# A decoder layer on one core: the causal mask added in array quarters, and the experts' cross-pair products and duplicate search moved

## The diff under test

It has four parts. In `scores` the mask product of each of the four banks is split into two on quarters of the array: 64 rows of the identity give 64 query rows of the mask, and the second half of the queries leaves out the first 64 keys; banks whose rows lie in different halves of the array follow each other. A no-operation is put between the wait and the first mask product. In the experts, `across` moves from the end of a step to behind the next step's first layer. `inner_doubles` moves behind the second gate (`silu(1)`), `cross_doubles` behind the fourth, and GpSimd's wait for the indices moves behind two more fetches.

```
             def scores(pairs):
                 maps = [(j, q) for j, h in pairs for q in (2 * h, 2 * h + 1)]
-                for _, q in maps:
-                    diagonal = psum[:, q, 0:4 * P].rearrange("p (a b) -> p a b", a=2)[:, :, 0:P]
-                    nc.tensor.matmul(diagonal, ident_b[:, :], tri_b[:, :, :], start=True, stop=False, skip_group_check=True)
+                for q in (q for n in range(2) for _, q in maps[n::2]):
+                    mine = slice(q // 2 * HD, q // 2 * HD + HD)
+                    for to in range(2):
+                        above = psum[to * HD:to * HD + HD, q, 0:4 * P].rearrange("p (a b) -> p a b", a=2)[:, :, to * HD:P]
+                        nc.tensor.matmul(above, ident_b[mine, mine], tri_b[mine, :, 0:P - to * HD], start=True, stop=False,
+                                         skip_group_check=True)
...
             def visit(s):
                     pe.wait_ge(head_done[0], r * UNITS + (s + 1))
+                    alone(pe)
                     scores([(s, 1), (s + 1, 0)] if s + 1 < UNITS else [(s, 1)])
...
                     pe.wait_ge(head_done[0], r * UNITS + UNITS)
+                    alone(pe)
                 scores([(0, 0)])
...
@@ GpSimd, experts
-            pool.wait_ge(to_in, 2)
             for q in range(QUADS):
                 for k in (2 * q, 2 * q + 1):
                     if k + AHEAD < PAIRS:
                         fetch(k + AHEAD)
                 if q:
                     pool.wait_ge(added, 32 * q)
+                else:
+                    pool.wait_ge(to_in, 2)
                 add(2 * q + 1, last_in)
                 add(2 * q, first_in)
@@ VectorE, experts
             silu(0)
+            silu(1)
             inner_doubles()
-            silu(1)
-            cross_doubles()
             for k in range(PAIRS):
                 if k >= 3 and k % 2:
                     first_pair((k - 3) // 2)
                 if k and k + 1 < PAIRS:
                     silu(k + 1)
+                if k == 2:
+                    cross_doubles()
                 if k and (k - 1) % 2:
                     last_pair(k - 1)
@@ TensorE, experts
             for k in range(PAIRS):
                 if k + 1 < PAIRS:
                     hidden_layer(k + 1)
+                if k >= 3 and k % 2:
+                    across((k - 3) // 2)
                 turn_gated(k)
                 if k + 2 < PAIRS:
                     turn_tokens(k + 2)
                 output_layer(k)
-                if k and (k - 1) % 2:
-                    across((k - 1) // 2)
@@ constants
-    tri = np.where(np.arange(P)[None, :] > np.arange(P)[:, None], MASKED, 0.0)
+    tri = np.where(np.arange(P)[None, :] > np.arange(P)[:, None] % HD, MASKED, 0.0)
```

## What the kernel has to compute

```
x = x + attn(layernorm(x))      # 16 heads, two 256 x 256 score maps each, DH = 32
x = x + xattn(layernorm(x), ctx)
x = x + moe(layernorm(x))
# attn, for each batch and head
s1, s2 = q1 @ k1.T * scale + mask, q2 @ k2.T * scale + mask     # mask = triu(-inf, k=1)
diff = softmax(s1) - lam * softmax(s2);  out = diff @ v         # then a norm and Wo
# moe: 4096 tokens, top 8 of 64 experts, the first 64 tokens of an expert kept
h = silu(xg[e] @ w1[e].T) * (xg[e] @ v1[e].T);  y[e] = h @ w2[e]
out[token] += weight * y[e]     # scatter-add: a token can come from several experts
```

## Baseline

| | before |
|---|---|
| median of 3 runs (lowest to highest) | 1851.73 us (1850.1 to 1853.26) |
| profiled execution: its time, its span | 1852.62 us, 1850.8 us |
| TensorE busy, weight loads | 1712.2 us (93%), 906.8 us (49%) |
| VectorE, ScalarE, GpSimd busy | 1320.5 us (71%), 829.8 us (45%), 705.5 us (38%) |
| mean granted TensorE clock | 0.973 |

### Profiler output for the unedited kernel

One profiled execution on the slowest core, in us unless ns is written; L12 is line 12 of the kernel. 1 busy time (PEld: TensorE's weight loads), 2 busy tenths in 40 slices (PEclk: granted clock), 3 DMA queues, 4 the chain that ended last, 5 costly groups with the idle time before them and its releaser, 6 DMA issues. The chain is left out here.

```text
span 1850.8 us, 29775 instructions
## 1 busy us (share of the span) xinstructions
PE 1712.2 (93%) x8898; PEld 906.8 (49%) x8898; DVE 1320.5 (71%) x3721; ACT 829.8 (45%) x2962; POOL 705.5 (38%) x903
## 2 busy tenths in 40 slices
PE   5799999999999999999999999999999879489996
PEld 2454645454555555555555555555555444223331
DVE  3576787878778778787878787878777764465553
ACT  0454545454545454545454545454545542122221
POOL 2344444444444444444444444434343330123332
PEclk9899999999999999999999999999999999699998
DMA  5000001000100010001000010100000416499994
GB/s 201 24 1 12 35 25 35 24 34 24 34 24 34 24 34 24 34 24 34 24 28 30 23 35 23 35 23 24 15 32 12 190 44 241 133 331 381 373 376 89
DMA packets 45219, 145.46 MB, mean 79 GB/s; under 512 B 3632, under 2 KB 3888, under 8 KB 44912
## 3 DMA queue, kind: packets, MB, share of 16 engines
q1 hardware_dynamic: 38000, 127.02, 18.0%
q0 software_dynamic: 7168, 17.83, 4.1%
HBM read 118.08 MB, written 26.76 MB: 78 GB/s over the span
## 5 line engine op out<-in xcount | busy, mean ns | idle before, releaser
L419 POOL TENSOR_SCALAR ex<-ex,rden 128x128 f32<-128x128 f32 (+1 forms) x512 | 403.7, 804 | 535.5 <-DVE cmul L694 535.5
L477 ACT ACTIVATE ex<-psum,low 128x128 f32<-128x128 f32 (+1 forms) x1024 | 417.0, 422 | 406.2 <-DVE low L685 405.9
L939 PE MATMUL psum<-wqkv_sb,xnT 128*128 128x512 f32 x768 | 357.4, 610 | 6.7 <-DVE rope L676 5.8
L685 DVE TENSOR_REDUCE low<-psum 128x2 f32<-128x256 f32 (+1 forms) x512 | 259.7, 549 | 58.9 <-PE psum L969 58.9
L939 PE MATMUL psum<-wo_sb,oT 128*128 128x512 f32 x512 | 226.7, 597 | 3.6 <-DVE oT L830 3.4
L939 PEld LDWEIGHTS psum<-wqkv_sb,xnT 128*128 128x128 f32 x768 | 140.9, 193 | 162.1 <-issue 162.1
L703 DVE SCALAR_TENSOR_TENSOR diff<-ex,cmul 128x128 f32<-128x128 f32 (+1 forms) x512 | 189.4, 432 | 42.7 <-POOL ex L419 42.6
L477 ACT ACTIVATION_READ_ACCUMULATOR ex<-psum,low 128x1 f32 x1024 | 211.5, 207 | 0.0
L398 POOL TENSOR_SCALAR ve<-mv 128x1 f32<-128x1 f32 x96 | 21.9, 229 | 377.9 <-DVE mv L650 377.8
L485 ACT COPY diffT<-psum 128x384 f32<-128x384 f32 x256 | 111.2, 494 | 91.5 <-PE psum L949 91.1
L939 PEld LDWEIGHTS psum<-wo_sb,oT 128*128 128x128 f32 x512 | 95.5, 191 | 113.2 <-issue 108.9
(11 more groups left out here) (170 smaller groups left out, 2437.8 us busy)
## 6 DMA issues: line engine op xcount, KB each, us to landing
w_slot<-wexp SPq DMA_DIRECT2D x32, 1536.0 KB, 15.2
w_slot<-wexp SPq DMA_DIRECT2D x32, 768.0 KB, 17.2
table<-row SPq DMA_DIRECT2D x16, 576.0 KB, 2.9
xt<-x SPq DMA_DIRECT2D x16, 512.0 KB, 3.3
ct<-ctx SPq DMA_DIRECT2D x16, 512.0 KB, 3.3
x<-x SPq DMA_DIRECT2D x16, 512.0 KB, 3.3
out<-x SPq DMA_DIRECT2D x16, 512.0 KB, 2.7
wqkv_sb<-wqkv SPq DMA_DIRECT2D x3, 1024.0 KB, 8.7
```

Source lines behind the costliest of these rows:

```text
L419: ins = nc.gpsimd.tensor_scalar(ex[:, j % 2, 2 * h, s], ex[:, j % 2, 2 * h, s], rden[:, j % 2, k:k + 1], None, ALU.mult)
L477: ins = nc.scalar.activation(ex[:, j % 2, q, s], psum[:, q, s], ACT.Exp, bias=low[:, j % 2, k:k + 1], scale=-1.0, accum_out=den[:, j % 2, ...
L685: ins = vec.tensor_reduce(low[:, j % 2, at:at + 2], psum[:, 2 * h:2 * h + 2, t * P:P + 2 * t * P], AX.X, ALU.min)
L939: return nc.tensor.matmul(out_, lhsT, rhs, start=start, stop=stop)
```

## Timing with the edit

The kernel now needs 1.3% less time.

| | before | after |
|---|---|---|
| median of 4 runs (lowest to highest) | 1851.82 us (1850.1 to 1853.26) | 1828.94 us (1826.55 to 1830.6) |
| ratio, 95% interval | | 0.9873 (0.986 to 0.9885) |
| profiled execution: its time, its span | 1852.62 us, 1850.8 us | 1830.6 us, 1828.8 us |
| attention part (start to the first transposed list of the experts) | 1601.2 us | 1596.8 us |
| experts part (from there to the end of the span) | 249.6 us | 232.0 us |

The change takes 22.9 us off the median. The last two lines are of the two profiled executions: there 4.4 us came from the attention part and 17.6 us from the experts, against the 24 and 16 us of the prediction. The split of single executions is rough: with the experts' code of the changed kernel their part took 232.0, 234.2 and 235.8 us in three of them.

The account below looks back on a forecast made before the run. TensorE was taken to set the pace in the attention rounds. From 1851.7 us, 24 us (mask), 13 us (waits ahead of products across pairs) and 3 us (later search) came off: 1812 us, range 1798 to 1836 us.

Parts of the forecast that it names:

- the 24 and 16 us of the prediction: Whole kernel: 24 us less from the mask in the attention rounds, 16 us less from the experts.
- Mask products on quarters of the array work side by side: Attention visits: eight quarter products overlap, as in the experts, where eight take no longer than four, 1.08 us.
- The way to slower that the prediction named: Attention mask: quarter products don't overlap, eight take 1.06 us, 68 us more, kernel 1904 us; chance of slower 0.07.
- The mask term: Attention visits: mask at 0.28 us instead of 0.53, 0.25 x 128 = 32 us less, counted as 24 us.
- The no-operation costs something: Ahead of the attention mask: the added no-operation has a cost, unsized, one reason for counting 24 instead of 32 us.
- The waits of 1.0 us ahead of the product across pairs, 13 us: Experts: about 14 of 16 TensorE waits for VectorE's copy go, less 0.1 us each for the emptied bank: 13 us.
- I expect no wait for weights: Experts: weights are asked for eight pairs ahead, so TensorE doesn't wait for them; no time counted.
- The search behind more gates, 3 us: Experts' start: second pair's gate loses its 5.8 us wait, first product across waits perhaps 3 us; 3 us stay.

## Afterwards

### Why the prediction was right in direction and range, and wrong on the mask

**What made the kernel faster.** Mostly the experts: with their part of the change alone the kernel was 13.8 us faster, with the mask part alone 9.6 us, and with both 22.9 us. In the experts TensorE no longer stands still for VectorE's copy ahead of each product across pairs (the one that sums outputs of tokens which two neighbouring pairs share); the period of two pairs fell from 13.4 to 12.4 us. The forecast was 40 us less, 24 us from the mask and 16 us from the experts, at 1812 us; 1828.94 us lies in its range of 1798 to 1836 us.

**Mask products on quarters of the array work side by side: right.** The prediction read it off the experts' output layers, where products on four quarters start within 0.02 us. A visit puts the mask into the banks of its score maps and then adds the scores; the mask of four banks fell from 0.53 to 0.34 us. The way to slower that the prediction named, 0.13 us for each of the eight products, didn't come.

**The mask term, 0.25 us in each of 128 visits, 32 us, cut to 24: the step that failed.** The mask part alone measured 9.6 us. Mask and lead-in (the step from the work ahead to the first mask product) together give 8 us by the traces, and three errors explain the difference.

- *The time of the mask.* It was put at 0.28 us and is 0.34. Visits with two banks before, 0.31 to 0.32 us, and with four, 0.53, tell about 0.11 us for each product and 0.10 us that stays whatever the number of products. With quarters, two products that follow each other take 0.22 us, and 0.12 us remain.
- *The count.* There are 144 visits, and 32 of them have only two banks. Both of their banks use the same rows of the array, so two products of 256 columns pass one after another on one quarter, as before: 0.30 to 0.33 us after, no gain. That leaves 0.19 x 112 = 21 us, from visits with four banks.
- *The lead-in.* The step from the work ahead to the first mask product grew by 0.09 us in each visit, 0.09 x 144 = 13 us. The weight loads (PEld) show why. In the kernel before, on the timeline:

```profile
740.03 0.10 PEld L965 LDWEIGHTS psum<-tri_b,ident_b 128*128 128x128 bf16 x1 [0.24 <-issue]
...
740.99 0.54 PEld L969 LDWEIGHTS psum<-kT,qT 32*128 32x128 f32 x16 [0.21 <-issue]
```

and after:

```profile
739.03 0.14 PEld L967 LDWEIGHTS psum<-tri_b,ident_b 64*64 64x64 bf16 x8 [0.76 <-issue]
...
739.37 0.54 PEld L972 LDWEIGHTS psum<-kT,qT 32*128 32x128 f32 x16 [0.20 <-issue]
```

The whole-array load started 0.43 us before its product at 740.46 us, while the 128x512 products still ran. A load of another tile shape starts only with its product: the quarters' at 739.03, and the scores' strips of 32 rows in both kernels. That holds throughout the profiled execution of the kernel before: of 612 loads that change the shape, 588 start within 0.003 us of their product and none more than 0.11 us ahead. It isn't that loads of quarters can't run ahead; behind other quarters they do, as in the experts of the kernel before (the load at 1800.58 us for the product at 1801.01 us):

```profile
1800.58 0.13 PEld L1489 LDWEIGHTS psum<-y,same 64*64 64x64 f32 x1
...
1801.01 0.59 PE L1489 MATMUL psum<-y,same 64*64 64x512 f32 x1
```

The change of shape ahead of the mask thus costs 0.09 us, and the quarters put one more change into every visit. Giving the first bank of each visit a whole-array product again showed it: its load ran ahead and the lead-in went back to 3.44 us, but the mask went back to 0.53 us, as the quarters behind the whole product started 0.20 us after it, where products of one shape follow each other in 0.11 us. The kernel took 1840.94 us, 12.0 us more than with all banks on quarters. The Trainium skill, page "TensorEngine Tiling (Array Packing)", section Key Properties, says that changing the tiling mode drains TensorE; this trace agrees, with 0.09 us.

**"The no-operation costs something": not seen.** The kernel before with the no-operation alone took 1852.9 against 1852.14 us, ratio 1.0003 (0.9994 to 1.0013).

**The clock took some of the rest in the profiled execution.** Stretches of a light round near the start and of one near the end, in the kernel before and then after (start:end, length, busy us of PE, PEld, DVE, ACT and POOL, granted clock, DMA share, GB/s):

```profile
120.00:130.00 10.00, 9.76 (x71) 6.36 (x70) 7.20 (x27) 6.06 (x19) 1.24 (x2) 0.93 0.01 3
1460.00:1465.00 5.00, 2.46 (x22) 1.25 (x16) 4.86 (x15) 3.11 (x16) 0.80 (x2) 1.00 0.03 11
```

```profile
120.00:130.00 10.00, 9.90 (x57) 6.61 (x55) 4.82 (x20) 5.50 (x15) 0.61 (x1) 0.50 0.01 3
1460.00:1465.00 5.00, 4.03 (x29) 2.60 (x30) 3.49 (x9) 1.91 (x9) 1.86 (x3) 0.50 0.01 2
```

After, TensorE ran there at half clock, 1.2 GHz, after it had waited 2.2 us for VectorE in the first place, and 1.7 and 1.6 us for VectorE and ScalarE in the second. The kernel before has nearly the same waits there (2.3, and 1.6 and 1.5 us) and dips too, but for some 7 and 3 us where the changed kernel's dips last 17 and 10 us; set against the kernel before, visit by visit, the longer dips cost some 3.5 and 2.3 us. So the profiled execution shows 4.4 us in the attention part, where the medians give 9.6 us. The mask-only kernel's profiled execution had both too, and with 1848.41 us was the longest of its four. Whether the mask brings these dips in every run is open: its other runs, 1839.76 to 1844.34 us, suggest not, and the kernel with the first mask product whole had only the short ones.

**The waits of 1.0 us ahead of the product across pairs, 13 us: the mechanism right, and about the size.** The periods shortened by the 1.0 us that was expected: twelve periods of the changed kernel took 12.4 instead of 13.4 us, 12.5 us in all. With this move alone the kernel gained only 9.9 us, because of the next point.

**"I expect no wait for weights": right for the changed kernel, but by luck.** The forecast took eight pairs of lead as enough and didn't ask what a shorter period does to it. With the product across pairs moved alone, TensorE waited 2.5 us for weights near the end, and then ran a first layer in 4.27 instead of 2.80 us, most of it at half clock; with the experts' part alone it waited 1.3 us. By the landings in the traces, the weights of the last two first layers were there 17 and 15 us before use in the kernel before, and 0.1 and 0.3 us before use in the changed kernel. The DMA engines were full before (first row) and stayed so (second row; columns as above), so a period that is 8% shorter eats into the lead of the loads:

```profile
1664.00:1691.00 27.00, 24.88 (x134) 8.97 (x132) 13.89 (x32) 7.47 (x16) 10.38 (x8) 1.00 1.04 379
```

```profile
1664.00:1691.00 27.00, 26.51 (x144) 9.88 (x145) 15.86 (x38) 8.05 (x17) 11.98 (x10) 1.00 1.04 373
```

The share is 1.04 in both, and 379 and 373 GB/s were moved. The scatter-adds show it too: ScalarE's copies into `y` waited 25.7 us for them before and 49.7 us after in the same stage, without holding up TensorE in that execution:

```profile
ACT y L1312 <- DMA out<-y,to_idx: 49.7, 13, 4.9
```

In the execution with the first mask product whole, whose experts code is the same, these waits were 57.6 us, TensorE waited 4.8 us for ScalarE, and the experts part took 235.8 instead of 232.0 us.

**The search behind more gates, 3 us: not shown.** The second pair's gate no longer waits (5.8 us in the profiled execution before, but 3.4 us in that of the kernel with the no-operation alone, whose experts code is the same), and the first product across pairs waits 3.3 us for the late search, where 3 us had been guessed. But the period behind that product then takes 13.7 instead of 12.4 us. The second product across pairs starts 51.6 us into the experts part, and 51.9 us with the product moved alone and the search left in place; so hardly anything is left of the 3 us. The whole experts' part did gain 3.9 us more than the moved product alone, but in the profiled executions the difference, 3.0 us, lies in a single late period, with its wait for weights. Whether the search's place has a share in that wait is open.

### What to carry to other kernels

Cost a split onto parts of the array by the whole stretch, from the product ahead to the product behind: a change of tile shape keeps the next weight load from running ahead, here 0.09 us a visit, which took back 13 of the 21 us that the overlap gave. Count the calls by their sizes, since the small ones may gain nothing. And when TensorE is given back time beside DMA engines that are already full, look at how far ahead the transfers are: the next limit can be only a few per cent away.

### What the runs showed of the hardware that was not expected

- A weight load of the same shape as the products in flight started 0.43 us ahead of its own product (whole arrays ahead of the mask, quarters in the experts); one of another shape (such as 128x128 to 64x64, 64x64 to 32x128, 128x128 to 32x128) starts with it, within 0.003 us in 588 of the 612 changes of the kernel before.
- A no-operation of TensorE behind a wait costs nothing that can be measured (1.0003, 0.9994 to 1.0013).
- TensorE kept up a period of 12.4 instead of 13.4 us with DMA engines at a share of 1.04 in both; the limit showed in single waits for weights of 1.3 and 2.5 us late in the stage, and in one execution in 4.8 us of waits for ScalarE, which itself waited for the scatter-adds.
